# Moving the beta scaling of solved systems from VectorE to GpSimd, with the transposes back one row later

## The diff under test

GpSimd multiplies the solved systems of the first three rows of a round by beta, each after its zeroing of the next row's solve buffer and after VectorE's last subtraction of the row. VectorE transposes a row's result back after column 7 of the next row's substitution. The fourth row is still scaled by VectorE and turned back at the end.

```diff
--- before.py
+++ after.py
@@ -628,6 +628,16 @@
         def each_head(x, n):
             return x.unsqueeze(2).broadcast_to([P, n, HQ, C])
 
+        solve = [unit(s, SOLVE).rearrange("p (i m j) -> p i m j", i=C, m=4) for s in range(NS)]
+
+        def scale_inverse(engine, s):
+
+            for g in range(K2):
+                bcol = unit(s, BETAP).rearrange("p (k j m e) -> p k m j e", k=K2, j=C, m=2)[:, g, :, :, 0]
+                last = engine.tensor_tensor(solve[s][:, :, 2 * g:2 * g + 2], solve[s][:, :, 2 * g:2 * g + 2],
+                                            bcol.unsqueeze(1).broadcast_to([P, C, 2, C]), ALU.mult)
+            return last
+
         def kd_octet(s, o, g):
 
             return unit(s, KD, OC * QP, (o % 2 * K2 + g) * OC * QP).rearrange("p (c h t) -> p c h t", c=OC, h=HQ)
@@ -779,6 +789,9 @@
                     if s:
                         pool.wait_ge(prods.sem, prods.at(it, s - 1, NO * K2 - 1))
                         nc.gpsimd.tensor_tensor(unit(s - 1, SOLVE), zeros(K2 * T), zeros(K2 * T), ALU.add).then_inc(solve_zero.sem, 1)
+                    if s >= 2:
+                        pool.wait_ge(solve_sub.sem, solve_sub.at(it, s - 2, C - 2))
+                        scale_inverse(nc.gpsimd, s - 2).then_inc(solve_scaled.sem, 1)
 
                 def expand(q, kind, src, c):
                     for s in (2 * q, 2 * q + 1):
@@ -1278,7 +1291,6 @@
                 scale_heads(1, QF)
 
                 prb = [unit(s, PRB).rearrange("p (i m j) -> p i m j", i=C, m=4) for s in rows]
-                solve = [unit(s, SOLVE).rearrange("p (i m j) -> p i m j", i=C, m=4) for s in rows]
 
                 def start_solve(s):
                     dve.wait_ge(prods_read.sem, prods_read.at(it, s, NO * K2 - 1))
@@ -1310,12 +1322,6 @@
 
                 def end_solve(s):
 
-                    dve.wait_ge(solve_sub.sem, solve_sub.at(it, s, C - 2))
-                    for g in range(K2):
-                        bcol = unit(s, BETAP).rearrange("p (k j m e) -> p k m j e", k=K2, j=C, m=2)[:, g, :, :, 0]
-                        last = nc.vector.tensor_tensor(solve[s][:, :, 2 * g:2 * g + 2], solve[s][:, :, 2 * g:2 * g + 2],
-                                                       bcol.unsqueeze(1).broadcast_to([P, C, 2, C]), ALU.mult)
-                    last.then_inc(solve_scaled.sem, 1)
                     dve.wait_ge(solve_scaled.sem, solve_scaled.at(it, s))
                     for g in range(K2):
                         last = nc.vector.transpose(by_chunk(s, X_INV)[:, g].rearrange("p c i -> p i c"),
@@ -1327,7 +1333,12 @@
                     start_solve(s)
                     for j in range(C - 1):
                         solve_column(s, j)
-                    end_solve(s)
+                        if s and j == 7:
+                            end_solve(s - 1)
+                dve.wait_ge(solve_sub.sem, solve_sub.at(it, NS - 1, C - 2))
+                dve.wait_ge(solve_scaled.sem, solve_scaled.at(it, NS - 2))
+                scale_inverse(nc.vector, NS - 1).then_inc(solve_scaled.sem, 1)
+                end_solve(NS - 1)
 
                 for q in range(PAIRS):
                     dve.wait_ge(solve_back.sem, solve_back.at(it, 2 * q + 1))
```

## What the kernel has to compute

```python
B, L, H, D = k.shape            # b = beta * k, v = beta * v
def step(carry, xs):
    W_t, W_avg = carry
    i, Ki, Qi, Vi, Bi = xs
    KiT = jnp.swapaxes(Ki, -1, -2)
    T = jnp.tril(Bi @ KiT, k=-1)
    inv = jnp.linalg.inv(eyeC + T)
    Ui = inv @ (Vi - Bi @ W_t)
    W_new = W_t + KiT @ Ui
...
```

## Baseline

| what | before |
|---|---|
| median of 3 executions | 3248.49 us (3248.32 to 3256.5) |
| profiled execution, its own time | 3253.24 us |
| its span in the profile | 3251.4 us |
| TensorE (PE) busy | 2573.9 us, 79% |
| VectorE (DVE) busy | 1785.6 us, 55% |
| ScalarE (ACT) busy | 1395.3 us, 43% |
| GpSimd (POOL) busy | 1156.7 us, 36% |
| chain that ended last: PE, DVE, POOL | 66%, 15%, 5% of the span |

### Profiler output for the unedited kernel

The page is one execution under the profiler, slowest core; times in us unless marked ns, Lnnn a source line. Parts: engine busy times, 40 slices in busy tenths (PEclk is TensorE's granted clock), DMA queues, the critical chain, the costliest instruction groups (busy, mean ns, idle before and its releaser), DMA issues.

```text
span 3251.4 us, 134771 instructions
## 1 busy us (share of the span) xinstructions
PE 2573.9 (79%) x58488; PEld 1862.4 (57%) x58489; DVE 1785.6 (55%) x3888; ACT 1395.3 (43%) x3259; POOL 1156.7 (36%) x1781
## 2 busy tenths in 40 slices
PE   5987778788777878977787897678785199988887
PEld 4544668544467854446785444578453188854554
DVE  2367765445776544577654456865564166643332
ACT  2338345433834543373454337345332044433332
POOL 0234334023523402352340335244013776044551
PEclk9998656899865689986668998656887599999999
DMA  8600000200000020000002000000412499742332
GB/s 300 207 26 1 4 1 1 79 1 26 1 4 1 1 79 1 26 1 4 1 1 78 1 26 1 4 1 1 170 52 104 149 328 318 245 146 88 122 119 61
DMA packets 149075, 225.64 MB, mean 69 GB/s; under 512 B 11824, under 2 KB 124784, under 8 KB 148336
## 3 DMA queue, kind: packets, MB, share of 16 engines
q1 hardware_dynamic: 72816, 96.86, 9.0%
q10 hardware_dynamic: 57600, 75.51, 6.5%
q0 software_dynamic: 18432, 50.36, 4.8%
HBM read 109.44 MB, written 113.25 MB: 68 GB/s over the span
## 4 chain that ended last, share of the span: by engine, by line
PE 66%; DVE 15%; issue 8%; POOL 5%; ACT 5%; DMA 1%; SPq 1%; ACTq 0%; DVEq 0%; POOLq 0%
PE ps L1525 61%; DVE mem L1306 3%; DVE mem L1309 3%; POOL xin_slots_q L812 2%; PE ps L1818 2%; POOL mem L747 2%; PE ps L1869 1%; POOL mem L751 1%; DVE mem L1316 1%; PE ps L1884 1%; ACT mem L907 1%; DVE mem_c L1512 1%; DVE mem L1287 1%; DVE mem L1197 1%; POOL mem_c L805 1%
## 5 line engine op out<-in xcount | busy, mean ns | idle before, releaser
L1525 PE MATMUL ps<-mem 32*32 32x32 f32 (+4 forms) x50656 | 1352.5, 234 | 273.1 <-issue 126.2
L1525 PEld LDWEIGHTS ps<-mem 32*32 32x32 f32 (+1 forms) x50656 | 971.0, 143 | 644.9 <-issue 581.6
L1525 PE MATMUL ps<-mem_c 128*128 128x128 f32 (+4 forms) x2152 | 504.0, 374 | 33.6 <-POOL mem_c L805 15.6
L1525 PE MATMUL ps<-mem,mats 128*32 128x128 f32 (+4 forms) x2624 | 366.3, 368 | 146.3 <-DVE mem L1267 40.7
L785 POOL TENSOR_TENSOR mem<-mem,tabs 128x64 f32<-128x64 f32 x1024 | 269.8, 294 | 441.8 <-PE ps L1525 311.2
L992 ACT ACTIVATE mem<-mem,tabs 128x64 f32<-128x64 f32 x1024 | 290.8, 339 | 315.9 <-PE ps L1525 238.0
L1525 PEld LDWEIGHTS ps<-mem,mats 128*128 128x128 f32 (+2 forms) x2624 | 279.3, 202 | 235.2 <-issue 84.0
L1525 PEld LDWEIGHTS ps<-mem_c 128*128 128x128 f32 (+2 forms) x2152 | 301.7, 193 | 156.5 <-issue 138.0
L1082 ACT ACTIVATE mem_c<-ps,mem_c 64x128 f32<-64x128 f32 x240 | 87.4, 364 | 230.2 <-PE ps L1525 205.6
L747 POOL TENSOR_TENSOR mem<-mem 128x1024 f32<-128x1024 f32 x48 | 112.1, 2376 | 199.2 <-ACT mem L907 199.2
L1818 PE MATMUL ps<-mats,mem_c 128*128 128x128 f32 x480 | 91.7, 274 | 91.2 <-DMA mem_c<-xin_slots_q 90.3
(11 more groups left out here) (164 smaller groups left out, 3467.0 us busy)
## 6 DMA issues: line engine op xcount, KB each, us to landing
x_rows<-mem ACTq DMA_DIRECT2D x32, 512.0 KB, 3.1
mem_c<-x_rows SPq DMA_DIRECT2D x32, 512.0 KB, 4.6
mem<-in_x ACTq DMA_DIRECT2D x20, 512.0 KB, 6.9
xin_slots_q<-mats SPq DMA_DIRECT2D x5, 2048.0 KB, 7.5
xin_slots_k<-mats SPq DMA_DIRECT2D x5, 2048.0 KB, 7.5
xin_slots_v<-mats SPq DMA_DIRECT2D x5, 2048.0 KB, 7.5
mem_c<-xin_slots_q SPq DMA_DIRECT2D x20, 512.0 KB, 5.4
yout_slots_q<-mem_c ACTq DMA_DIRECT2D x20, 512.0 KB, 5.8
```

The costliest lines, as they stand in the source:

```text
L1525: return nc.tensor.matmul(dst, lhsT, rhs, start=start, stop=stop)
```

## Expected

VectorE was taken to bound the solve stage. Of 6.15 us saved a round, 4.5 were kept after about 1.6 for a zeroing: 18 us over four rounds, giving 3230 us, 8 in 10 between 3219 and 3243.

## On the chip

Change in run time: -0.72%.

The changed kernel takes 3227.23 us (median of four executions, 3220.68 to 3230.81) against 3250.23 us for the kernel before (four executions, 3248.32 to 3256.5): a ratio of 0.9928, 95% interval 0.9913 to 0.9943, so 0.7% faster.

The account below looks back on a forecast made before the run.

Parts of the forecast that it names:

- VectorE bounds the stage, and what leaves it leaves the end, in all four rounds: Solve stage: VectorE runs without a gap, 17.50 us between beta multiplies; GpSimd's scan waits, so time removed shortens every round.
- The gross saving is 6.15 us a round: Solve stage: three of four pairs of beta multiplies leave VectorE, 3 x 2.05 us a round, 24.6 us in all.
- GpSimd needs about 2.5 us a row, hidden under the next row's transposes: After each solve: GpSimd's two multiplies take 2.5 us, starting beside VectorE's 1.91 us of transposes, which they do not hold up.
- Products of rows three and four come 3 to 5 us later, still in time: GpSimd's key work stands behind its wait for a solve, delaying these products 3 to 5 us, still ahead of their solves.
- The last zeroing falls among the columns and costs 1.6 us a round: GpSimd's last zeroing in the solve stage moves from beside a transpose to among VectorE's columns, costing about 1.6 us a round.
- The strongest way to slower: Solve stage: GpSimd multiplies hold VectorE throughout, 7.5 us a round; with zeroing, 3 us a round net loss, 3260 us; slower 0.06.

## Review

### Why the prediction was right, and which of its steps were not

The main cause: in the solve stage (in each round, from the first transpose of the products to the last transpose back) VectorE is the bound, and the change takes three of four pairs of beta multiplies, 6.1 us a round, off it, while VectorE goes on with the next row. The four solve stages shrank from 321.55 to 299.91 us together, 21.6 us of a gain of about 23 us (ratio 0.9928). Both halves are needed. With the transposes back late but the multiplies left on VectorE the kernel took 3249.56 us, and with the multiplies on GpSimd but the transposes back at once 3249.72 us, against 3247.67 us for the kernel before in the same series; in the second of these VectorE stood still for 3.1 us a row, more than the 2.0 us that its own multiplies took.

The prediction said 3230 us, 18 us less than before; measured were 3227.23. Step by step:

- *VectorE bounds the stage, and what leaves it leaves the end, in all four rounds.* Right: the stages are 5.3, 4.6, 5.4 and 6.3 us shorter, and the scan starts that much earlier.
- *The gross saving is 6.15 us a round.* Right: VectorE's scaling fell from 8.1 to 2.0 us in the first round, and by 25.5 us over the four.
- *GpSimd needs about 2.5 us a row, hidden under the next row's transposes.* Wrong in size and in consequence. A pair takes 3.03 us, the transposes 1.99, and the first column operation after them ends only when the multiplies do: 1.06 us instead of 0.26, in three rows about 2.4 us a round. Over four rounds that is 9.5 us, for which the prediction had no term. The key multiply, 2.39 us, still holds one column operation as it did before, now in the second row instead of the first. With the multiplies cut to 0.50 us a pair these waits of 0.8 us are gone and the stages were 11.9 us shorter over four rounds, part of it by other operations that moved.
- *Products of rows three and four come 3 to 5 us later, still in time.* They were in time, but the delay was smaller: in the first round their zeroings, which follow the products, came 0.6 and 2.5 us later. Counted from the start of the stage, the third row's came 0.5 us earlier to 0.8 us later in the four rounds, the fourth row's 0.1 to 3.0 us later. GpSimd's wait for the first solve ended earlier than in the kernel before, at 361.2 instead of 364.5 us, because the key multiply no longer stands in that solve's way.
- *The last zeroing falls among the columns and costs 1.6 us a round.* Wrong in three rounds of four. In the first it began at 390.57 beside the transpose back, which had started at 390.24, and cost 0.3 us; only in the third round did it hold a column operation, for 2.00 us instead of 0.42. And the third row's zeroing, which before held a column operation for about 2 us in every round, now did so only in the second round and elsewhere fell beside another transpose back. That the place does this was shown by moving the transposes back from column 7 to column 3: both zeroings then held a column operation in every round (2.11 and 1.99 us in the first, where 0.41 and 0.42 are usual), the stages grew by 9.35 us in all, and the kernel took 3234.4 us.

So the error on the multiplies and the error on the zeroing had opposite signs. The prediction took 6.6 us off over four rounds, for the zeroing, and nothing for the multiplies. VectorE's columns in fact cost 5.5 us more (212.76 against 207.28 us): about 9.5 us for the ends of the multiplies, less about 3.9 us for zeroings that no longer fall among them. That the total came out so close is therefore in part luck: the two errors, about 9.5 and 10.5 us, nearly cancel. Nor did the prediction foresee that zeroings and transposes back would meet: in the first round the third row's zeroing came 12.3 us after GpSimd began its multiplies, and the transpose back 12.4 us after VectorE began the row; in the second round the zeroing came one column operation too early and missed it.

The strongest way to slower named in the prediction, that each multiply on GpSimd holds VectorE for its whole length, did not come about: two thirds of each pair lie beside the transposes and the memset behind them, which ran undisturbed (1.99 us for two transposes beside the multiplies, 1.97 in the kernel without multiplies on GpSimd; 0.11 us for the memset). The Trainium skill's page "SBUF — State Buffer", section "SBUF: two separate sides", says that the port pair shared by VectorE and GpSimd is locked for a whole instruction, and that on VectorE's side it is taken by operations in a 2-port performance mode and, against a GpSimd operation that reads SBUF, by those with two SBUF inputs. The trace agrees for two inputs: the first column operation beside the multiplies ended at 364.44 us and the multiplies at 364.33, while the transposes, with one input, did not notice them.

What stays open: the stretches between the solve stages, whose instructions the change does not touch, differ by -2.9 to +4.7 us between the two profiled executions and sum to about -2.5 us with the tail. In the six profiled kernels they last 481.6 to 490.4 us, and the longer ones go with a lower mean granted clock of TensorE, which lies between its two levels of 1.2 and 2.4 GHz: 490.4 us at 0.80 of the higher level and 484.0 at 0.82 in the changed kernel, 481.6 at 0.84 with the transposes back after column 3. No run isolates that.

### What to carry to other kernels

Work taken off the engine that bounds a stage was gained here only when that engine had other work to do until the result returned; the move and the deferral of the consumer had to be made together. When the work goes to GpSimd, look for what VectorE runs at that moment: beside transposes and memsets it was free here, beside two-input operations each GpSimd operation's remaining length was lost. So place the consumer where it also covers other GpSimd operations that would otherwise hold a column, price it by the timeline of both engines, not by busy shares, and look at every round: the same place covered six of eight zeroings here, and four columns earlier none.

### What the runs showed of the hardware that was not expected

- On GpSimd the in-place multiply of 512 elements by a broadcast beta takes 1.5 us (1516 to 1557 ns over 24) against 1.05 us on VectorE, a ratio of about 1.45; the key spreading that the prediction's estimate was taken from took 2.48 us for four of 256 elements, or 1.24 us for 512. The Trainium skill's page "GPSIMD Engine Reference", section "Engine selection", gives GpSimd as about twice as slow for operations with two inputs; the ratio here is smaller.
- GpSimd's zeroing reads a table of zeros, and holds VectorE like its other operations of two inputs: beside it a VectorE column operation of 0.3 to 0.4 us took 1.9 to 2.1 us, and in one place a pair of VectorE multiplies 3.76 us instead of 2.0, with the zeroing at 2.69 instead of 1.89. A transpose beside it took the usual time (1.90 us for two).
